# Later transfers of the feature operands in a six-layer linear attention kernel

## The diff under test

The eight transfers of a unit are issued in two groups of four, with no waits between the transfers of a group other than on their operands. The four of k wait, in step i, for the second values of unit a (`attended`). The four of q go to the head of the next step, where they wait for the first half of its scores (`scores_ready`). Each 32 rows of `pairs` get a semaphore of their own, and logits and operands wait on that.

```diff
+            def set_beside(u, j):
+                for term in range(2):
+                    src = (qk, sq)[term]
+                    ck.wait("operands_ready", u, 4, 2 * j + term + 1)
+                    for i in range(NG):
+                        row = 32 * (2 * j + i) + 16 * term
+                        sp.dma_start(pairs[row:row + 16, :, :], src[HC * i:HC * (i + 1), j, :])\
+                            .then_inc(s[f"paired{2 * j + i}"], 16)
...
             for g in steps:
+                if g.f is not None:
+                    ck.wait("logits_ready", g.f - 1, 4, 4)
+                    if g.a is not None:
+                        ck.wait("scores_ready", g.a, 8, 4)
+                    set_beside(g.f, 1)
...
                 if g.p is not None:
                     ck.wait("logits_ready", g.p - 1, 4, 4)
-                    for j in range(2):
-                        for term in range(2):
-                            src = (qk, sq)[term]
-                            ck.wait("operands_ready", g.p, 4, 2 * j + term + 1)
-                            for i in range(NG):
-                                row = 32 * (2 * j + i) + 16 * term
-                                if 2 * j + term > 0:
-                                    ck.wait(f"paired{i}", g.p, 64, 32 * j + 16 * term)
-                                sp.dma_start(pairs[row:row + 16, :, :], src[HC * i:HC * (i + 1), j, :])\
-                                    .then_inc(s[f"paired{i}"], 16)
+                    if g.a is not None:
+                        ck.wait("attended", g.a, 2, 2)
+                    set_beside(g.p, 0)
...
-                    ck.wait(f"paired{row % 2}", f, 64, 32 * (row // 2) + 32)
+                    ck.wait(f"paired{row}", f, 32, 32)
...
-                    ck.wait(f"paired{i}", f - 1, 64, 32 * j + 16 * term + 16)
+                    ck.wait(f"paired{2 * j + i}", f - 1, 32, 32)
```

More of the change, by code:

```diff
@@ L134, in build @@
             x_loaded0 x_loaded1 stats0 mv0 vep0 rstd0 z0_ready z0_transposed x0_dim x0_tok
-            projected operands_ready paired0 paired1 logits_ready features_ready q_masked v_projected v_stored
+            projected operands_ready paired0 paired1 paired2 paired3 logits_ready features_ready q_masked v_projected v_stored
             k_transposed ktok_stored scores_ready pw_ready kv_ready state_added state_ready
```

## The program it belongs to

```python
q = proj(Wq[l], bq[l])
k = proj(Wk[l], bk[l])
v = proj(Wv[l], bv[l])
def _favor_phi(x, omega):
    x = x * D_HEAD ** (-0.25)
    u = jnp.einsum('bhsd,dm->bhsm', x, omega)
    nrm = 0.5 * jnp.sum(x * x, axis=-1, keepdims=True)
    phi = jnp.concatenate([jnp.exp(u - nrm), jnp.exp(-u - nrm)], axis=-1)
    return phi * M_FEAT ** (-0.5)
...
scores = jnp.where(mask, jnp.einsum('bhcim,bhcjm->bhcij', Qc, Kc), 0.0)
num = jnp.einsum('bhcij,bhcjd->bhcid', scores, Vc) + jnp.einsum('bhcim,bhcmd->bhcid', Qc, kv_pre)
den = scores.sum(-1) + jnp.einsum('bhcim,bhcm->bhci', Qc, ks_pre)
out = num / (den[..., None] + ATT_EPS)
```

## Where the time went without the edit

| | before |
|---|---|
| time, median of 3 runs | 2592.59 us (2591.44 to 2598.16) |
| time of the profiled execution | 2585.12 us |
| span of the profiled execution | 2583.3 us |
| granted TensorE clock, mean | 0.954 |
| TensorE busy (PE) | 2229.5 us, 86% |
| VectorE busy (DVE) | 1722.6 us, 67% |
| ScalarE busy (ACT) | 1219.0 us, 47% |
| GpSimd busy (POOL) | 947.0 us, 37% |
| chain that ended last | PE 74%, issue 12%, DVE 10%, POOL 3%, DMA 1% |

### Its profile

How to read it: one execution, slowest core, us unless ns; L and a number is a source line. 1 busy time by engine, 2 the same in 40 slices (tenths; PEclk the granted TensorE clock), 3 DMA queues, 4 the chain that set the end, 5 groups by cost and what they waited for, 6 DMA issues and landing times.

```text
span 2583.3 us, 135806 instructions
## 1 busy us (share of the span) xinstructions
PE 2229.5 (86%) x60744; PEld 1773.6 (69%) x60744; DVE 1722.6 (67%) x5549; ACT 1219.0 (47%) x2033; POOL 947.0 (37%) x1025
## 2 busy tenths in 40 slices
PE   4789888888889898989898988888888889988896
PEld 3576667676767676767676767667676667777775
DVE  2567776666666667677666676767676767666664
ACT  2445445454544445454545454545454445454542
POOL 3365654242423233334243333333333424232324
PEclk9999999999999989999999999999999999999989
DMA  4212211121111111111112111112111111222220
GB/s 105 59 48 60 56 48 52 40 71 44 46 50 44 52 54 53 48 48 49 50 46 71 44 46 50 44 52 63 52 44 52 43 53 48 65 67 66 66 62 27
DMA packets 114260, 138.35 MB, mean 54 GB/s; under 512 B 15248, under 2 KB 62992, under 8 KB 113680
## 3 DMA queue, kind: packets, MB, share of 16 engines
q1 hardware_dynamic: 113680, 129.67, 17.9%
HBM read 20.56 MB, written 8.39 MB: 11 GB/s over the span
## 4 chain that ended last, share of the span: by engine, by line
PE 74%; issue 12%; DVE 10%; POOL 3%; DMA 1%; ACT 0%; SPq 0%; POOLq 0%; DVEq 0%; ACTq 0%
PE G L330 21%; PE G L466 10%; PE B L427 10%; PE X L385 7%; PE B L416 5%; DVE pw L669 5%; PE G L359 4%; PE G L367 4%; PE X L352 3%; PE G L451 3%; PE G L444 3%; PE G L400 3%; PE G L437 2%; DVE z L661 1%; DVE stats L653 1%
## 5 line engine op out<-in xcount | busy, mean ns | idle before, releaser
L669 DVE TENSOR_TENSOR pw<-X,cst 128x512 f32<-128x512 f32 x768 | 476.2, 683 | 110.6 <-PE X L385 110.6
L578 ACT ACTIVATE relu<-G,vec 128x512 f32<-128x512 f32 x384 | 263.9, 688 | 500.6 <-PE G L330 487.0
L427 PE MATMUL B<-vbd,pw 128*32 128x18 f32 x24576 | 296.1, 190 | 228.8 <-issue 228.6
L551 ACT ACTIVATE qk<-G,vec 128x512 f32<-128x512 f32 x192 | 132.1, 688 | 745.9 <-PE G L330 742.5
L330 PE MATMUL G<-h_dim,w 128*128 128x256 f32 (+1 forms) x1378 | 446.9, 473 | 0.9 <-ACT h_dim L608 0.9
L427 PEld LDWEIGHTS B<-vbd,pw 128*32 128x32 f32 x24576 | 271.8, 113 | 239.9 <-issue 238.0
L872 POOL TENSOR_TENSOR x_tok<-z,r 128x512 f32<-128x512 f32 x96 | 123.5, 1286 | 837.6 <-DVE z L661 837.6
L466 PE MATMUL G<-w,relu 128*128 128x128 f32 x3072 | 385.2, 279 | 0.8 <-ACT relu L578 0.8
L466 PEld LDWEIGHTS G<-w,relu 128*128 128x128 f32 x3072 | 359.3, 192 | 17.2 <-issue 16.2
L330 PEld LDWEIGHTS G<-h_dim,w 128*128 128x128 f32 x1378 | 284.8, 220 | 71.5 <-issue 28.9
L732 DVE TENSOR_TENSOR vbd<-G,r 64x512 f32<-64x512 f32 x192 | 132.3, 689 | 230.0 <-PE G L359 227.0
(11 more groups left out here) (69 smaller groups left out, 3341.5 us busy)
## 6 DMA issues: line engine op xcount, KB each, us to landing
pairs<-qk SPq DMA_DIRECT2D x384, 128.0 KB
pairs<-sq SPq DMA_DIRECT2D x384, 128.0 KB
xin<-in_x SPq DMA_DIRECT2D x16, 256.0 KB, 3.3
xe<-in_x SPq DMA_DIRECT2D x16, 256.0 KB, 3.3
result<-res SPq DMA_DIRECT2D x16, 256.0 KB, 2.3
xin<-result SPq DMA_DIRECT2D x16, 256.0 KB, 3.0
result<-x_tok SPq DMA_DIRECT2D x16, 256.0 KB, 3.2
w<-in_W SPq DMA_DIRECT2D x12, 256.0 KB, 4.7
```

What stands on the lines that cost most here:

```text
L427: last = mm(B[32 * t:32 * t + 32, 0:2 * H * D1].rearrange("p (c h k) -> p c h k", c=2, h=H)[:, :, head, :], pw[:, m, row, at:at + 32], vbd ...
L578: act.activation(relu[:, k, :], bank_of[("h0", "h1", "h2", "h3")[k], b][:, :], ACT.Relu, bias=vec[:, b // NB, V_BF1 + k:V_BF1 + k + 1]).th ...
L669: v.tensor_tensor(pw[:, m, row, :].rearrange("p (a t) -> p a t", a=8), X[:, row, :].rearrange("p (a t) -> p a t", a=8), cst[:, C_CAUSAL:C_ ...
```

## Expected

The kernel was taken as bound by TensorE, busy for 86% of the span. Without the whole hole, 2592.6 - 228.6 = 2364 us; with two thirds gone, 152 us, the forecast was 2440 us, range 2345 to 2600 us.

## Timing with the edit

New time over old: 0.9588, so faster.

The changed kernel takes 2491.79 us (median of 4 runs, 2487.91 to 2504.4), beside 2595.38 us for the kernel before on the same chip (4 runs, 2591.44 to 2605.52). The ratio of the means, which takes in a fifth run of the changed kernel (2473.96 us), is 0.9588, with a 95% interval of 0.9532 to 0.9644: faster by 4.1%.

A forecast was written before the change was run, and what follows sets the result against it.

The forecast's parts named there:

- a hole in TensorE's second values: Some thirty matmuls into the second values (line 427), TensorE stops nearly every step for an instruction fetch; 228.6 us in all.
- The step that failed in size: In the second values, the fetch stands behind operand transfers; moving them away removes two thirds of the hole, 152 us.
- The rival that the forecast named: In the second values, the hole is the fetch's own and only moves; with late q, 2690 us; slower: 0.17.
- What comes back: During the scores, some gain returns as fetches behind four transfers, and as VectorE's sums; no separate size given.
- VectorE's sums: Work on VectorE that the hole hid was expected to take back some of the gain; no separate size given.
- Whether q lands in time: Before the logits, q has 7.3 us; four transfers at once should take some 5 to 6 us and land in time.
- The slower outcome that was named: At the logits, four q transfers land a microsecond late each step, adding 96 us, giving 2690 us; slower: 0.17.

The follow-up runs named there:

- the chain of waits put back: Against the changed kernel, both holds stay, but within each group the squares wait until the plain operands have landed, two transfers in flight, not four; 2596.88 us, ratio 1.019.

## Afterwards

### Why the kernel became faster, and by less than forecast

**The main cause.** The transfers no longer run from the first to the second values, where TensorE takes up its instructions fastest (128 loads and 128 matmuls in 1.3 us in the first values). What decides is that k is held until the second values are done: with that hold alone taken out, all else of the change kept, the kernel took 0.997 of the time before (0.9932 to 1.0008), against 0.9588 with it. The traces show what the hold keeps apart. TensorE's instructions come as DMA packets of 16 KB, and such a packet took 1.07 us in the mean with no data packet in flight and 1.30 with one, in the kernel before. The packet that starts between the first values and the second products with the states took 1.42 us (median) before, 1.08 in the changed kernel and 1.46 with k not held; ahead of those products TensorE idled 33.4, 0.5 and 46.4 us. Per step the change gained 1.0 us from the key transposes to the end of the second values (0.41 and 0.59), and paid back 0.44 us in the second scores, where the transfers now meet a fetch.

**What the hole is.** The forecast took a hole in TensorE's second values, 228.6 us in all, for a fetch of instructions, and this was right: in nearly every step a packet of the instruction queue starts within half a microsecond of the hole's beginning, and TensorE resumes some 1.4 us behind its end. A packet holds 256 instructions (480 packets for 122,963 on record). With 124 more matmuls and loads at the start of the program the hole moved from behind 62 to behind 194 loads and matmuls of the values: 132 later, which is 256 less 124, the next edge of a packet.

**The step that failed in size.** The forecast read the hole "as a fetch that stands behind these transfers" and let two thirds of it go, 152 us. It lost a fifth, 45 us (228.6 to 183.8). The fetch does not stand behind the transfers for most of the hole: it begins only about when TensorE has run dry, and takes 2 us by itself. With the transfers cut to 1 KB each the hole still stood in 56 of 94 steps with 2.22 us in the mean, where the kernel before has 2.55 and the changed one 2.34. So the transfers owned some 0.3 us of each hole, and some holes as a whole: 130.2 of the 228.6 us were left in that run, so by it at most some 98 us were theirs, where the forecast let 152 go. Of the 45 us some 18 come from shorter holes (86 x 0.21) and 26 from fewer (11 x 2.34). The rival that the forecast named, that the hole is the fetch's own, was right on this point, though the hole stayed in its place instead of moving. That the forecast time, 2440 us, was only 52 us off is luck in part. It comes from gains that the forecast did not count: the matmuls with the states lost 33 us of idle time (33.4 to 0.5), and TensorE's busy time fell by 20 us. With the 45 us of the hole, and less 24 us in the second scores, that is 74 of the 81 us between the profiled executions.

**What comes back.** The forecast expected part of the gain to return as fetches that stand behind four transfers during the scores. Right: the scores' idle time without a named releaser went from 4.2 to 28.2 us. It takes the transfers of k for this, which still run when the scores begin: with k let go early and q issued behind the first scores as in the change, the second scores took 1.13 us a step as before, against 1.57 in the change. The forecast also expected VectorE's sums to show once the hole was gone. In the change the hole stayed; where it shrank to 63.0 us, with the chain of waits put back, the scores waited 31.1 us for VectorE instead of 20.0, and 27.5 with the transfers cut to 1 KB, so that price is some 8 to 11 us.

**Whether q lands in time.** The forecast gave q 7.3 us before the logits and 5 to 6 us to land. Measured over the steps, the logits start 7.7 us behind the first q transfer (median), its last packet has ended after 6.4, and its landing is signalled after 7.2. Slower than thought, and in time by half a microsecond: the matmuls of the logits wait 4.3 us for transfers in the whole run. The slower outcome that was named, q late for the logits, is what the kernel with the chain of waits put back does: its logits take 3.63 us a step instead of 1.25, and it runs at 1.019 of the time before (1.0112 to 1.0268).

**The parts do not add.** Four at once without the holds gives 1.041 (1.0308 to 1.0513), the holds with the chain 1.019, and both together 0.9588. Four at once puts more data in front of a fetch that it meets (without the holds the packet at the second values took 1.75 us in the median, before 1.23), and the holds leave q too little time unless the four go at once. The hold of q is not needed: without it the ratio is 0.9644 (0.9573 to 0.9714), because q stands behind k in the same queue. Nor is the price of the data gone: with the transfers cut to 1 KB, which leaves most of the operands uncopied, the ratio is 0.9323 (0.9253 to 0.9394).

**What stays open.** Why some steps have no hole. With the transfers cut to 1 KB, in 40 steps, the packet starts 2.1 to 2.8 us before the key-value product in a step without a hole, and 0.7 to 1.3 us after its start in the others. In the kernel whose logits wait for q only 27 of 94 steps have a hole, so a wait elsewhere may let the fetch get ahead; no run isolates that. Open is also where the 20 us come from that TensorE was busy for less.

### What to carry to other kernels

Where a matmul engine stops at the same place in every step and the profile names only "issue", look at the instruction queue's packets before blaming a neighbour: if a packet starts when the hole starts, moving data away shortens the hole but does not close it. Test it by putting some instructions more at the start; if the hole moves to the next edge of a packet, it is a fetch. Moving transfers and letting more of them run at once are one decision: here neither alone made the kernel faster (1.019 and 1.041 of the time before), and both together did.

### What was not expected of the hardware

The place of the blocks is worth more than the whole change: 62 more matmuls and as many weight loads at the start, of work cut into smaller pieces, took the changed kernel from 0.9588 to 1.0579 of the time before, and made two holes a step out of one.

Holes can cost a second time, by the clock. In the step of after shown above the granted clock was 1.00 in the hole and 0.58 in the 3.5 us behind the values, between the levels of 1.2 and 2.4 GHz, and eight matmuls of the hidden layer took 3.39 us. In a step of before they took 1.99 us behind its hole, at 1.00:

```profile
1320.25 1.99 PE L330 MATMUL G<-h_dim,w 128*128 128x256 f32 x8
```

```profile
1320.30:1322.30 2.00, 2.00 (x12) 1.74 (x11) 1.86 (x7) 0.70 (x2) 0.00 (x0) 1.00 0.24 73
```

So a hole does not always bring it. Over the run the clock was at its lower level at some time in the 5 us behind 45 of the 76 holes of the second values in the changed kernel, and behind 51 of 87 in the kernel before (of all 96 steps); behind second values without a hole it was there in none of 20 and none of 9 steps. In all the clock was at that level for 239.6 us before and 215.8 after. The mean granted clock is lowest in two slow kernels: 0.929 with both holds out and 0.934 with the chain put back, where before has 0.954 and the kernel with its transfers cut to 1 KB 0.968. With the blocks moved it is 0.960 in spite of two holes a step, so the number of holes alone does not set it.
